# Reordering the passage from a retention layer to the second attention in a fused three-layer kernel

## The edit

In retention, the pairs of units 4 to 7 are multiplied by sine and cosine straight out of PSUM, and a DMA swaps their rows where VectorE shuffled them. The gate products (`gated_output`) are split between GpSimd (units 0, 1, 4, 5, 6) and VectorE (2, 3, 7); before, GpSimd had 0 to 5. The output products of the first sequence stand behind the last scores. The drain of the retention loop is written out on every engine, among the norms and pairs of FFN1. The last two output products stand behind the first scores of FFN1, and its values are spread over its first units. FFN1's first pairs are no longer read by ScalarE. One of two fill blocks goes.

```diff
-OG_POOL = RUNITS - 2
+OG_POOL = (0, 1, 4, 5, 6)
...
-DMA_FROM = {FFN0: 4, FFN1: 1}
-BY_ACT = {FFN0: (3,), FFN1: ()}
+DMA_FROM = {FFN0: 4, RET: RHP, FFN1: 1}
+BY_ACT = {FFN0: (3,)}
...
-            (5, 0): [("pair", 7)], (5, 1): [("gates", 5)], (6, 1): [("gates", 6)],
-            (RUNITS - 1, 1): [("output", 0)], (RUNITS, 1): [("gates", 7)], (RUNITS + 1, 1): [("next_zT", 0)]}
+            (5, 0): [("pair", 7)], (5, 1): [("gates", 5)], (6, 1): [("gates", 6), ("gates", 7)],
+            (RUNITS - 1, 0): [("output", 0)], (RUNITS, 1): [("next_zT", 0)]}
...
-            return (four[0], four[1], four[2], pt_ps[0], pt_ps[1], ctx_ps[:, :], pt_ps[0], pt_ps[1])[j]
+            return (ctx_ps[:, :], pt_ps[0], pt_ps[1], ctx_ps[:, :], ctx_ps[:, :], pt_ps[0], ctx_ps[:, :], ctx_ps[:, :])[j]
...
+            src, dst = (rturn_tile[u % 2], rswap_tile[u]) if layer == RET else (turn_tile[u % 2], swap_tile[u % 2])
...
+            for u in range(DMA_FROM[RET], RUNITS):
+                swap_pairs(sp, RET, u)
...
             def retention():
+                rotated(RET, RET_EARLY)
+                rsqrt(RET, 0, 1)
+                rotated(RET, RET_EARLY + 1)
                 pool.wait_ge(s_acc.sem, s_acc.at(FFN0, UNITS))
                 pool.memset(W["masks"][:, 0:P], 0.0).then_inc(s_ready, 1)
+                for u in range(RUNITS - 1):
+                    if u >= 1:
+                        root(u - 1)
                     if RHP <= u + 2 < RUNITS:
                         rotated(RET, u + 2)
+                    if u - RLAG in OG_POOL:
+                        gated_output(u - RLAG)
+                rsqrt(FFN1, 0, 0)
+                gated_output(RHP)
+                root(RUNITS - 2)
+                root(RUNITS - 1)
+                gated_output(RHP + 1)
+                gated_output(RHP + 2)
...
-                    if u in (1, 2):
+                    if layer == FFN0 and u in (1, 2):
                         values(layer, 2 * u + 2)
                         values(layer, 2 * u + 3)
+                    if layer == FFN1 and u in (0, 1):
+                        values(layer, 2 * u)
+                        values(layer, 2 * u + 1)
+                    if layer == FFN1 and u in (4, 5):
+                        values(layer, u + 2)
...
+                scaled(RUNITS - 3)
+                fetch_exp()
+                output_out(RHP)
+                output_out(RHP + 1)
+                high_part(FFN1, 0, 0, col("g1"))
+                scaled(RUNITS - 2)
+                scaled(RUNITS - 1)
+                output_out(RUNITS - 2)
+                output_out(RUNITS - 1)
...
-                        if u == LAG + 1:
+                        if layer == FFN0 and u == LAG + 1:
...
+                    if layer == FFN1 and u == LAG:
+                        split(layer, 0, 1)
+                        pe.wait_ge(v_out.sem, v_out.at(layer, 4))
+                        values(layer, 4)
+                        values(layer, 5)
...
+                    if layer == FFN1 and u == 0:
+                        pe.wait_ge(*qk_read(FFN1, 1))
+                        values(FFN1, 0)
+                        pe.wait_ge(ot_out.sem, ot_out.at(RET, RUNITS - 1))
+                        values(FFN1, 1)
+                        for n in (RUNITS - 2, RUNITS - 1):
+                            pe.wait_ge(*gated_by_unit(n))
+                            retained_output(n)
+                    if layer == FFN1 and u == 1:
+                        values(FFN1, 2)
+                        pe.wait_ge(v_out.sem, v_out.at(FFN1, 1))
+                        values(FFN1, 3)
+                        pe.wait_ge(v_out.sem, v_out.at(FFN1, 2))
+                        fill(FILL_ENTRY, pt_ps[0])
+                    if layer == FFN1 and u in (LAG + 1, LAG + 2):
+                        pe.wait_ge(c_out.sem, c_out.at(FFN1, u - LAG))
...
-                    pe.wait_ge(og_out.sem, og_out.at(RET, RHP))
-                    output(RET, 0, 0, HP // 2)
+                    for n in range(RHP):
+                        pe.wait_ge(*gated_by_unit(n))
+                        retained_output(n)
...
+                outputs_turned(RHP + 1)
+                retained_context(RUNITS - 1)
+                side(RET_SIDES.index(("next_zT", 0)))
+                split(FFN1, 0, 0)
+                pair(FFN1, 0)
                 pair(FFN1, 1)
-                pe.wait_ge(og_out.sem, og_out.at(RET, OG_POOL))
-                output(RET, 1, 2, HP - 4)
-                values(FFN1, 0)
-                pe.wait_ge(og_out_dve.sem, og_out_dve.at(RET, 1))
-                output(RET, 1, HP - 4, HP - 2)
+                pe.wait_ge(*gated_by_unit(RHP))
+                retained_output(RHP)
+                outputs_turned(RUNITS - 2)
                 pe.wait_ge(*qk_read(FFN1, 0))
                 pair(FFN1, 2)
-                pe.wait_ge(og_out_dve.sem, og_out_dve.at(RET, 2))
-                output(RET, 1, HP - 2, HP)
-                values(FFN1, 1)
-                values(FFN1, 2)
-                pe.wait_ge(ot_out.sem, ot_out.at(RET, RUNITS - 1))
-                values(FFN1, 3)
+                outputs_turned(RUNITS - 1)
+                pe.wait_ge(*gated_by_unit(RHP + 1))
+                retained_output(RHP + 1)
...
+                if layer == RET and by_dma(RET, u):
+                    dve.wait_ge(qk_acc.sem, qk_acc.at(RET, u + 1))
+                    if by_dma(RET, u - 2):
+                        dve.wait_ge(*swapped_by_dma(RET, u - 2))
+                    ps = two(qk_ps(RET, u))
+                    dve.tensor_tensor(two(rturn_tile[u % 2]), ps, table(W["rsin"]), ALU.mult).then_inc(qk_mul.sem, 1)
+                    dve.tensor_tensor(two(rqk_tile[u]), ps, table(W["rcos"]), ALU.mult).then_inc(qk_read_dve.sem, 1)
+                    return
...
+                    if 1 <= u < RUNITS - 1:
+                        group_stats(u - 1)
+                        group_variance(u - 1)
+                    if 0 <= u - RLAG < RHP and u - RLAG not in OG_POOL:
+                        gated_output(u - RLAG)
...
             def retention_done():
 
+                retained(0)
+                variance(FFN1, x, 0)
+                group_stats(RUNITS - 2)
                 normalised(FFN1, x, 0)
+                group_variance(RUNITS - 2)
                 low_part(FFN1, 0, 0, col("g1"))
-                for n in range(OG_POOL, RUNITS):
-                    gated_output(n)
+                group_stats(RUNITS - 1)
+                group_variance(RUNITS - 1)
+                rotate(FFN1, 0)
+                rotate_sum(FFN1, 0)
+                rotate(FFN1, 1)
+                gated_output(RUNITS - 1)
+                rotate(FFN1, 2)
...
-            rotate(FFN1, 0)
-            rotate_sum(FFN1, 0)
-            rotate_by_sine(FFN1, 1)
-            retained(1)
-            variance(FFN1, x, 1)
-            rotate_by_cosine(FFN1, 1)
-            normalised(FFN1, x, 1)
-            rotate(FFN1, 2)
```

More of the change, by code:

```diff
@@ L258, in build @@
         og_in = [two(G[:, k * T:(k + 1) * T]) for k in (2, 3)]
+        rturn_tile = [G[:, k * T:(k + 1) * T] for k in (4, 5)]
         hsb = [V[:, k // 4, (k % 4) * SEQ:(k % 4 + 1) * SEQ] for k in range(NH)]
@@ L343, in by_act @@
         def by_act(layer, u):
-            return layer != RET and (u < QKS or u in BY_ACT[layer])
+            return layer == FFN0 and (u < QKS or u in BY_ACT[layer])
         side_bank = lambda n: (proj_ps, ctx_ps)[n % 2][:, :]
@@ L350, in build, with gated_by_unit @@
         ro_ps = pt_ps
+        def gated_by_unit(n):
+            by = og_out if n in OG_POOL else og_out_dve
+            return by.sem, by.at(RET, sum((m in OG_POOL) == (n in OG_POOL) for m in range(n + 1)))
         def ot_ps(n):
@@ L394, in build @@
         qk_acc = signal("qk_acc", UNITS, RUNITS)
-        by_dma = lambda layer, u: layer != RET and DMA_FROM[layer] <= u < UNITS - 1
+        by_dma = lambda layer, u: DMA_FROM[layer] <= u < (RUNITS if layer == RET else UNITS - 1)
         s_swapped = [sem(f"s_swapped{j}") for j in range(2)]
@@ L673, in rotated @@
                 if by_dma(layer, u):
-                    pool.wait_ge(qk_cos.sem, qk_cos.at(layer, u + 1))
+                    if layer == RET:
+                        pool.wait_ge(*qk_read(RET, u))
+                    else:
+                        pool.wait_ge(qk_cos.sem, qk_cos.at(layer, u + 1))
                     pool.wait_ge(*swapped_by_dma(layer, u))
@@ L720, in attention @@
                         rsqrt(layer, 1, 0)
-                    for n in (([1, 2] if layer == FFN0 else [2]) if u == 0 else []):
+                    for n in ([1, 2] if u == 0 else []):
                         rotated(layer, n)
+                    if layer == FFN1 and u == 0:
+                        rsqrt(layer, 0, 1)
                     for n in made_beside(u - 1):
@@ L747, in experts, with root @@
                         rotated(RET, RET_ROTATED[e])
[L749 to L758, removed]
+            def root(n):
```

(126 more changed lines are left out.)

99 lines of the change are left out of this document (27 added, 72 removed).

## The computation

```python
def retention(x):                       # H, D, V = 8, 64, 128
    q, k = rotary(x @ Wq.T), rotary(x @ Wk.T)
    v, g = x @ Wv.T, x @ Wg.T
    scores = q @ k.T * D ** -0.5 * decay          # per head, causal
    o = scores @ v                                # per head
    o = (o - mean(o)) * rsqrt(var(o) + EPS)       # group norm of each head
    o = (o * gn_weight + gn_bias) * silu(g)
    return o @ Wo.T

def ffn(x):                             # H = 16, HD = 64, 31 experts, top 3
    xn = rmsnorm(x, gamma1)
    q, k, v = xn @ q_w + q_b, xn @ k_w + k_b, xn @ v_w + v_b
    attn = softmax(causal(rope(q) @ rope(k).T / 8))
    attn_out = (attn @ v) @ o_w + o_b + xn
    ...                                 # router, experts, residuals
x = x + 0.5 * ffn(layernorm(x))
x = x + retention(layernorm(x))
x = x + 0.5 * ffn(layernorm(x))
```

## Where the time went without the edit

| | before |
|---|---|
| time, median of 3 | 325.25 us |
| lowest | 324.99 us |
| profiled execution, time | 325.08 us |
| its span on the slowest core | 323.3 us |
| PE busy | 306.5 us (95%) |
| DVE busy | 229.7 us (71%) |
| ACT busy | 223.3 us (69%) |
| POOL busy | 159.7 us (49%) |
| granted TensorE clock, all 40 slices | 9 tenths or more |

### Its profile

How to read it: one execution, slowest core, us unless ns; L and a number is a source line. 1 busy time by engine, 2 the same in 40 slices (tenths; PEclk the granted TensorE clock), 3 DMA queues, 4 the chain that set the end, 5 groups by cost and what they waited for, 6 DMA issues and landing times.

```text
span 323.3 us, 6875 instructions; the slowest of 8 cores (322.6 to 323.3 us)
## 1 busy us (share of the span) xinstructions
PE 306.5 (95%) x2292; PEld 260.6 (81%) x2292; DVE 229.7 (71%) x737; ACT 223.3 (69%) x621; POOL 159.7 (49%) x253
## 2 busy tenths in 40 slices
PE   7777999999999999999999889899999999999995
PEld 7645777787899999997899778677778789999994
DVE  3999888865479837848799468998984545754451
ACT  2767878959896666527466766788885987556561
POOL 2247987976234622214267732798996623230000
PEclk9999999999999999999999999999999999999999
DMA  6991555262369039300000000222120005803740
GB/s 128 233 273 49 172 151 156 97 167 78 120 124 239 0 70 270 91 0 0 2 1 2 2 0 33 92 74 98 66 86 17 0 2 102 261 1 101 109 170 16
DMA packets 18418, 29.54 MB, mean 91 GB/s; under 512 B 3024, under 2 KB 6096, under 8 KB 18256
## 3 DMA queue, kind: packets, MB, share of 16 engines
q1 hardware_dynamic: 18384, 29.11, 33.3%
HBM read 22.15 MB, written 0.39 MB: 70 GB/s over the span
## 4 chain that ended last, share of the span: by engine, by line
PE 74%; DVE 15%; ACT 5%; POOL 3%; issue 2%; DMA 1%; SPq 0%; DVEq 0%
PE scores L1061 10%; PE bank L1061 9%; PE transposes L1284 9%; PE bank L1284 9%; PE scores L1119 6%; PE transposes L1061 6%; PE transposes L1137 5%; PE bank L1094 5%; PE bank L1150 5%; PE bank L1151 2%; DVE E L1639 1%; ACT G L848 1%; PE scores L1272 1%; PE scores L1123 1%; DMA c_cols<-in_cols 1%
## 5 line engine op out<-in xcount | busy, mean ns | idle before, releaser
L848 ACT ACTIVATE G<-scores,negm 128x128 f32<-128x128 f32 (+1 forms) x128 | 52.2, 421 | 20.8 <-DVE negm L1674 12.8
L717 POOL TENSOR_SCALAR G<-G,rinv 128x128 f32<-128x128 f32 (+1 forms) x128 | 52.7, 429 | 11.1 <-DVE rinv L1667 11.0
L924 ACT ACTIVATE V<-scores,c_cols 128x256 f32<-128x256 f32 x86 | 40.0, 475 | 20.5 <-PE scores L1061 20.1
L1731 DVE TENSOR_TENSOR V<-V,C 128x256 f32<-128x256 f32 x64 | 30.5, 496 | 11.3 <-ACT V L924 6.7
L1061 PE MATMUL scores<-actH,hi_rew 128*128 128x256 f32 x84 | 37.3, 444 | 0.0
L1284 PE MATMUL transposes<-V,c_rew 128*128 128x256 f32 x124 | 37.0, 380 | 0.0
L676 POOL TENSOR_TENSOR E<-E 128x512 f32<-128x512 f32 x25 | 32.8, 1311 | 3.7 <-DMA E<-E 2.8
L1284 PE MATMUL bank<-V,c_rew 128*128 128x256 f32 x124 | 34.3, 379 | 0.0
L1119 PE MATMUL scores<-E 64*128 64x128 f32 (+1 forms) x256 | 29.6, 349 | 3.7 <-POOL E L679 1.9
L924 ACT ACTIVATE V<-transposes,c_cols 128x256 f32<-128x256 f32 x42 | 20.0, 476 | 13.4 <-PE transposes L1061 13.4
L835 ACT ACTIVATE PT<-transposes 128x768 f32<-128x768 f32 x32 | 26.2, 819 | 1.6 <-PE transposes L1137 1.6
(11 more groups left out here) (324 smaller groups left out, 898.1 us busy)
## 6 DMA issues: line engine op xcount, KB each, us to landing
C<-gates SPq DMA_DIRECT2D x32, 256.0 KB, 9.2
E<-E SPq DMA_DIRECT2D x50, 128.0 KB, 2.1
PT<-gates SPq DMA_DIRECT2D x12, 256.0 KB, 6.0
staged<-in_rew SPq DMA_DIRECT2D x7, 256.0 KB, 7.7
c_rew<-in_rew SPq DMA_DIRECT2D x7, 256.0 KB, 3.4
c_decay<-in_decay SPq DMA_DIRECT2D x1, 1024.0 KB, 7.3
G<-in_wv SPq DMA_DIRECT2D x2, 256.0 KB, 6.3
c_ow<-in_ow SPq DMA_DIRECT2D x1, 512.0 KB, 8.6
```

The lines of the kernel that those rows point to most:

```text
L717: last = pool.tensor_scalar(w, w, rinv[:, n % NPB, q, h:h + 1], 1.0, ALU.mult, ALU.mult)
L848: last = act.activation(prob[:, u % NPB, h, a:b], S[u % 2][:, h, a:b], ACT.Exp, bias=negm[:, u % 2, q, h:h + 1], scale=-1.0 if layer == FF ...
L924: act.activation(hsb[e % NH], h_ps(e), ACT.Gelu, bias=col("shb1") if k == 0 else col("reb1", k - 1)).then_inc(h_out.sem, 1)
L1731: dve.tensor_tensor(hsb[e % NH], hsb[e % NH], row_of(layer, e), ALU.mult).then_inc(hg_out.sem, 1)
```

## A guess before measuring

TensorE was taken to bound the passage from retention to the second attention. Filler 0.9 plus half the idle time 2.0 made 2.9 us, perhaps 0.5 more; 325.25 - 3.2 gave about 322.0 us, range 319.3 to 325.7.

## Measured

Run time stayed within half a per cent, up by 0.38%.

| | before | changed |
|---|---|---|
| time, median of 7 | 324.99 us | 326.08 us |
| lowest | 324.62 us | 325.66 us |
| ratio, 95% interval | | 1.0038 [1.0026, 1.0049] |
| span of the profiled execution | 323.3 us | 323.9 us |

The change makes the kernel slower by 0.4%, about 1.2 us. The granted clock is 1.00 in both profiles from 150 to 230 us.

The account below looks back on a forecast made before the run.

Parts of the forecast that it names:

- TensorE bounds the passage, and only its idle time and filler can be won: From retention to the second attention TensorE is nearly full; the whole slack is about 5.8 us, and every product stays.
- A filler block is worth 0.9 us: Of two blocks of filler matmuls, 1.9 us in all, the change removes one, counted as 0.9 us gained.
- Half of the 3.9 us of idle time goes, 2.0 us: TensorE's idle time in the windows from 175 to 195 and 200 to 205 us, 3.9 us, halves: 2.0 us gained.
- the waits that the change adds: In-order waits: last gate and two output products ahead of the second scores; values 4 to 7 among first contexts, behind evictions.
- The sum itself: Filler 0.9 plus idle 2.0 makes 2.9 us, perhaps 0.5 more; 325.25 - 3.2 gives about 322.0 us.
- perhaps 0.5: A possible further gain of 0.5 us from the second filler block's place, beside the 2.9 us.
- The normalisation starts about 2 us earlier, and the second scores are freed from GpSimd's rotation: First sequence's output products come ahead, normalisation begins some 2 us earlier; second scores no longer wait for GpSimd's 2.25 us rotation.
- In retention the removed shuffle gains little: VectorE loses a 0.73 us shuffle for four retention pairs but takes two gate products; TensorE is nearly full there, little gain.
- Taking ScalarE off the first pairs helps: The change takes away the ScalarE hop on the second attention's first three pairs; no separate size given.
- The strongest way to the other side: the values wait on ScalarE in three units and hold contexts back: Values in first attention units wait on ScalarE, late gate products hold second scores: about 1 us for three units, 328 us.

## Afterwards

### Why the prediction was wrong

The forecast was about 322.0 us, 3.2 us faster; the changed kernel became 1.2 us slower.

The main cause: the change moves the last four value products of the second attention out of the pipeline's start, units 1 and 2, where without them TensorE waits 1.0 us for VectorE, into units 3 to 5. There TensorE is full, and each product stands between a PSUM bank that ScalarE must free and work that needs the same bank. With these four products alone moved, and into the banks that the change gives them, the kernel before ran in 329.1 us against 325.4, 3.4 us slower by the ratio (1.0106, interval 1.0092 to 1.0120): units 0 to 3 became 1.3 us shorter and units 3 to 6 became 4.6 us longer. With them moved one step forward again in the changed kernel the time was 324.7 us, 1.8 us under the changed kernel by the ratios and 0.6 us under the kernel before. Whether place or bank costs more was not tried. The rest of the change is therefore worth about 1.2 - 3.4 = -2.2 us, if the parts add up.

Point by point:

- *TensorE bounds the passage, and only its idle time and filler can be won.* Right in the main, but not exact. Between the first retention scores and the ninth scores of the second attention the kernel before takes 75.0 us (152.63 to 227.63) and the changed one 76.1 (152.15 to 228.22), about the difference in the time. The idle time in it went from 4.07 to 5.17 us, and a filler block of 0.6 us went away; the other 0.5 to 0.6 us of the loss are not marked as idle. Of the 3.3 us that the four late products alone cost in the passage, 2.6 us are marked idle time.
- *A filler block is worth 0.9 us.* Right in kind, a little large by the trace. The kernel before without its second filler block ran in 324.9 us against 325.6, 0.7 us faster by the ratio (interval 0.4 to 1.0), and its passage was 0.6 us shorter.
- *Half of the 3.9 us of idle time goes, 2.0 us.* This is the step that failed. The old waits did go: those of 1.09, 0.40, 1.24 and 0.16 us. The forecast named the waits that the change adds (values 4 to 7 among the first contexts, each behind an eviction; the late gate and output products), but gave them no term in its sum. New waits of 1.31 us (pair 5, for VectorE), 1.13 us (the first transposes, for the eviction of values 5) and 0.29, 0.33, 0.52, 0.26 and 0.16 us came, 4.0 us for 2.9: marked idle time grew by 1.1 us where the sum had it 2.0 us smaller. The largest wait counted in the 3.9 us beside these, 1.18 us for the low part of the first normalised sequence, stayed at 1.17.
- *The sum itself.* Filler 0.9 and idle time 2.0 make 2.9 us, and 3.4 with the "perhaps 0.5" for the second block's place; the 3.2 us subtracted are neither. No run measured the 0.5.
- *The normalisation starts about 2 us earlier, and the second scores are freed from GpSimd's rotation.* Right, and the lead is twice as large: counted from the last retention scores, VectorE's residual add starts after 4.7 us (177.52 to 182.25) for 8.7 (177.19 to 185.88), the first scores stand 5.9 us earlier and the second 4.6. But a head start is not a gain where the engine is full. Part of it was work pushed behind those scores (four value products of 0.7 us and two output products of 0.9 us, 4.6 us), and by the seventh scores it was gone: the steps from the fourth scores on took 7.08, 4.05 and 4.32 us for 4.31, 3.23 and 3.30.
- *In retention the removed shuffle gains little.* The change gains nothing there, since TensorE had no wait in that loop. But the swap by DMA was needed in the changed kernel, which the forecast did not see: with the shuffle put back the scores waited 0.44, 0.34 and 0.74 us for rotations, and the kernel lost 0.8 us by the ratios and 1.4 us of the passage in the trace. That the gate products given to VectorE are what needs the room is likely, not shown.
- *Taking ScalarE off the first pairs helps.* Right: with ScalarE reading them again the changed kernel ran in 327.9 us, 1.1 us slower by the ratios. ScalarE's copies stood ahead of the scaled retention outputs that the last transposes need, a wait of 1.13 us for 0.52.
- *The strongest way to the other side: the values wait on ScalarE in three units and hold contexts back.* The part on the values is what happened, and it was named as the unlikely case at 328 us; no wait for the late gate products stands ahead of the second scores in the changed trace. The forecast should have priced it first: 2.8 us of products in steps where TensorE is already full is a cost, unless what follows them at their old place moves up by as much. Here a hole opened there instead, 1.31 us of it a wait for VectorE.

The copy of the sixth value product (values 5) out of PSUM shows the mechanism in the changed kernel. ScalarE's queue has the exponentials of unit 2 ahead of the copies of values 4 and 5; those exponentials waited for VectorE's maxima, from 205.5 to 207.1 us. So values 5, issued at 207.9 us, were copied out only by 209.75, and the transposes that share their bank began at 209.90.

### What to carry to other kernels

Where one engine is full, a reordering is worth roughly the change of its idle time plus the filler it drops; here that sum missed the length of the passage by 0.4 to 0.8 us in the changed kernel, in the one with the values earlier and in the one with only the values late. Add up the waits that come as well as those that go, from the first changed unit to the first unit that steps evenly again, and don't take the earlier start of one product for a gain. In this kernel, products that nothing needs yet belonged into the pipeline's first units, where TensorE otherwise waited for VectorE; put later, they cost their full time, and waits for the banks that they share.

### What else the runs showed of the hardware

TensorE's clock fell behind a wait of 1.8 us. In the changed kernel with one VectorE instruction order altered, so that a wait of 1.31 us ahead of the fourth scores became 1.80 us, the granted clock was 0.50 (1.2 GHz) from 207 to 210 us on the slowest core, and four of the eight cores lost 1.5 to 1.8 us in this way. The other four, with the same wait, kept a clock of 1.00 and lost at most 0.1 us.

Two short VectorE instructions stood until a GpSimd pass over SBUF had ended. In the timelines of the changed kernel, VectorE first:

```profile
190.25 1.56 DVE L1674 SCALAR_TENSOR_TENSOR E<-E,qbh,CS 128x256 f32<-128x256 f32 x1
191.74 0.47 DVE L1674 SCALAR_TENSOR_TENSOR E<-E,c_cols,CS 128x256 f32<-128x256 f32 x1
...
199.31 1.05 DVE L1584 TENSOR_SCALAR wv<-mv 128x2 f32<-128x2 f32 x1
```

then GpSimd:

```profile
190.25 1.28 POOL L775 TENSOR_TENSOR C<-G,C 128x512 f32<-128x512 f32 x1
...
199.05 1.28 POOL L688 TENSOR_TENSOR E<-E 128x512 f32<-128x512 f32 x1 [1.31 <-DMA E<-E]
```

An instruction over 128x256 took 1.56 us while the GpSimd pass ran, and the next one of the same form and size 0.47 us right behind it; one over 128x2 took 1.05 us, and 0.17 us at 183.51 us, where it ran before the next GpSimd pass began. Not every instruction is held up: one over 128x256 that reads its data from PSUM took 0.47 us at 204.42 us, inside a GpSimd pass from 204.22 to 205.48. The Trainium skill, page "SBUF — State Buffer", section "SBUF: two separate sides", says that VectorE and GpSimd share a port pair as an exclusive lock, held for a whole instruction, which a VectorE instruction needs in a two-port mode, or with two SBUF inputs while the GpSimd one reads SBUF. The trace agrees: the delayed instructions ended at 191.81 and 200.36 us, right behind the GpSimd passes, which ended at 191.53 and 200.33. Whether a gate product on the other engine would have avoided it was not tried.
